# Masking, transposing and gating an expert's output per half of the rows

### Which function is being tuned?

```python
sx = jnp.einsum('bsh,ndh->bnsd', x, hl_w) + hl_b[None, :, None, :]
pad = sx == 0
...
scores = jnp.einsum('bnesd,bntd->bnest', q, k) * d ** 0.5 + causal
att = jax.nn.softmax(scores, axis=-1)
qkv = jnp.einsum('bnest,bntd->bnesd', att, v)
qkv = jnp.where(pad[:, :, None], 0.0, qkv)
out = jnp.transpose(qkv, (0, 1, 3, 2, 4)).reshape(b, nh, s, ne * d)
gs = jax.nn.softmax(jnp.einsum('bnsf,nef->bnse', out, gate_w) + gate_b[None, :, None, :], axis=-1)
mixed = jnp.einsum('bnsed,bnse->bnsd', out.reshape(b, nh, s, ne, d), gs)
```

### Which lines change?

The mask, the transposes' wait, and the gate matmuls of an expert become two jobs each, one for each half of the rows. The half with `c == 0` stands behind the first `oT` half of the expert's second pair, so that its mask moves from slot offset 29 to 15 of that pair, its transposes from 32 to 18 and its gate matmuls from 34 to 20; the half with `c == 1` keeps the slots of before. The gate logits of each half go to a ring buffer of their own and are added to `gl` by an add of their own.

```diff
@@ -72,9 +72,9 @@
 MIX_EXP, MIX_WEIGH, MIX_STORE = 1, 2, 8
 
 
-def MASK_AT(e):
-
-    return HEAD + (2 * e + 1) * STEPS + OT_AT[1] + 1
+def MASK_AT(e, c):
+
+    return HEAD + (2 * e + 1) * STEPS + OT_AT[c] + 1
 
 
 def maps_jobs(slot):
@@ -100,10 +100,11 @@
         if r == 0 and 0 <= q < PAIRS:
             jobs.append(("oT", q, c))
     for e in range(NE):
-        if slot == MASK_AT(e) + 3:
-            jobs += [("gT", e, c) for c in range(2)]
-        if slot == MASK_AT(e) + 5:
-            jobs.append(("gate", e))
+        for c in range(2):
+            if slot == MASK_AT(e, c) + 3:
+                jobs.append(("gT", e, c))
+            if slot == MASK_AT(e, c) + 5:
+                jobs.append(("gate", e, c))
     if s == Q_AT and p % 2 == 0 and p // 2 + 1 < NE:
         jobs += [("q", p // 2 + 1, c) for c in range(2)]
     return jobs
@@ -827,11 +828,13 @@
                             pool.wait_ge(mix_p, 2)
                             nc.gpsimd.tensor_tensor(expert(2), expert(2), expert(3), ALU.add).then_inc(mix_p, 1)
                         for e in range(NE) if maps is not None else []:
-                            if slot == MASK_AT(e):
-
-                                maps_taken(pool, ("oT", 2 * e + 1, 1))
-                                nc.gpsimd.tensor_tensor(expert(e), expert(e), pad[:, :].rearrange("p (t n d) -> p t n d", t=T, n=NH),
-                                                        ALU.mult).then_inc(masked, 1)
+                            for c in range(2):
+                                if slot == MASK_AT(e, c):
+
+                                    maps_taken(pool, ("oT", 2 * e + 1, c))
+                                    half = slice(HT * c, HT * (c + 1))
+                                    nc.gpsimd.tensor_tensor(expert(e)[:, half], expert(e)[:, half],
+                                                            pad[:, bank(c)].rearrange("p (t n d) -> p t n d", t=HT, n=NH), ALU.mult).then_inc(masked, 1)
                         for layer, name in units(slot, "pool"):
                             if layer == "opening":
                                 constants()
@@ -977,15 +980,15 @@
                         elif kind == "gT":
                             _, e, c = name
                             dst = open_maps(name)
-                            pe.wait_ge(masked, e + 1)
+                            pe.wait_ge(masked, 2 * e + c + 1)
                             transposes(dst, lambda t: outs[:, t, e, :, :].rearrange("p n d -> p (n d)"), half_tiles(c)).then_inc(m_ready, 1)
                         elif kind == "gate":
 
-                            e = name[1]
+                            _, e, c = name
                             dst = open_maps(name)
-                            maps_taken(pe, ("gT", e, 1))
-                            for t in range(T):
-                                last = nc.tensor.matmul(dst[:, t * NH * NE:(t + 1) * NH * NE], gT[:, cols(t)], w_gate[:, e, :], start=True, stop=True)
+                            maps_taken(pe, ("gT", e, c))
+                            for k, t in enumerate(half_tiles(c)):
+                                last = nc.tensor.matmul(dst[:, k * NH * NE:(k + 1) * NH * NE], gT[:, cols(t)], w_gate[:, e, :], start=True, stop=True)
                             last.then_inc(m_ready, 1)
                         elif kind == "oT":
                             _, p, c = name
@@ -1126,7 +1129,7 @@
                                                             src[:, :].rearrange("p (t n d) -> p t n d", t=HT, n=NH)[:, :, 2 * pair:2 * pair + 2, :], ACT.Copy)
                             last.then_inc(m_act, 1)
                         elif kind == "gT":
-                            if name[1] == 0 and name[2] == 0:
+                            if name[1:] == (0, 0):
                                 act.wait_ge(stored, 16)
                             nc.scalar.activation(gT[:, bank(name[2])], src[:, :], ACT.Copy).then_inc(m_act, 1)
                         elif kind == "fold":
@@ -1535,11 +1538,12 @@
                                 nc.vector.scalar_tensor_tensor(mz[:, g, :, 1], mrow[:, g, :, 0], -1.0, mz[:, g, :, 0],
                                                                ALU.mult, ALU.subtract).then_inc(mz_ready, 1)
                         elif kind == "gate":
-                            g2 = gl[:, :, :, :].rearrange("p t n e -> p t (n e)")
-                            add = b_gate[:, :].rearrange("p (o m) -> p o m", o=1).broadcast_to([P, T, NH * NE]) if name[1] == 0 else g2
-                            if name[1]:
-                                maps_taken(dve, ("gate", name[1] - 1))
-                            nc.vector.tensor_tensor(g2, src[:, 0:T * NH * NE].rearrange("p (t m) -> p t m", t=T), add, ALU.add).then_inc(m_vec, 1)
+                            _, e, c = name
+                            g2 = gl[:, HT * c:HT * (c + 1), :, :].rearrange("p t n e -> p t (n e)")
+                            add = b_gate[:, :].rearrange("p (o m) -> p o m", o=1).broadcast_to([P, HT, NH * NE]) if e == 0 else g2
+                            if e:
+                                maps_taken(dve, ("gate", e - 1, c))
+                            nc.vector.tensor_tensor(g2, src[:, 0:HT * NH * NE].rearrange("p (t m) -> p t m", t=HT), add, ALU.add).then_inc(m_vec, 1)
                         elif kind == "oT":
                             _, p, c = name
                             e, n0 = p // 2, 2 * (p % 2)
```

### Where does the old version spend its time?

One profiled execution on the slowest core, in us unless ns is written; L12 is line 12 of the kernel. 1 busy time (PEld: TensorE's weight loads), 2 busy tenths in 40 slices (PEclk: granted clock), 3 DMA queues, 4 the chain that ended last, 5 costly groups with the idle time before them and its releaser, 6 DMA issues. The chain is left out here.

```text
span 3801.7 us, 46980 instructions
## 1 busy us (share of the span) xinstructions
PE 2832.7 (75%) x14469; PEld 1712.4 (45%) x14488; DVE 2486.8 (65%) x7269; ACT 1500.6 (39%) x2960; POOL 1017.7 (27%) x868
## 2 busy tenths in 40 slices
PE   0045589877988698969886898779887998797334
PEld 0023445544545454544554455545454555454223
DVE  5646567757676757766775677586765465654788
ACT  0412235542455244524553345424552455354111
POOL 5444132224212321223211322242211000001455
PEclk9977779987999699979998899879997999798556
DMA  6444433225321424134323333252312120210220
GB/s 121 82 76 83 82 68 70 58 38 98 65 56 23 99 42 100 27 88 54 74 51 70 69 70 59 34 105 55 66 23 62 29 66 6 67 34 1 55 67 22
DMA packets 176536, 229.51 MB, mean 60 GB/s; under 512 B 41084, under 2 KB 132778, under 8 KB 176234
## 3 DMA queue, kind: packets, MB, share of 16 engines
q1 hardware_dynamic: 140256, 173.10, 16.4%
q0 software_dynamic: 23168, 47.49, 13.2%
q10 hardware_dynamic: 12810, 5.38, 0.5%
HBM read 137.76 MB, written 25.17 MB: 43 GB/s over the span
## 5 line engine op out<-in xcount | busy, mean ns | idle before, releaser
L1157 ACT ACTIVATE probs<-pc 128x512 f32<-128x512 f32 (+3 forms) x1536 | 730.2, 491 | 1072.8 <-PE acc L1023 571.1
L800 POOL DMA_INDIRECT feats<-table,idx x684 | 681.6, 996 | 1577.7 <-DVE agg L1464 1107.0
L967 PE MATMUL ring_m<-ks,qs 96*128 96x512 f32 (+3 forms) x1536 | 618.7, 436 | 179.1 <-DVE mrow L1525 64.1
L1521 DVE CUSTOM_DVE_ANT_0 ring_m<-ring_m,mask_max 128x128 f32<-128x128 f32 (+3 forms) x1024 | 497.2, 498 | 340.3 <-PE ring_m L967 314.0
L1007 PE MATMUL pc<-qs,ks 128*128 128x512 f32 (+3 forms) x1536 | 667.5, 444 | 60.6 <-ACT probs L1157 52.6
L1023 PE MATMUL acc<-probs,values 128*64 128x512 f32 (+3 forms) x3072 | 625.9, 531 | 0.0
L1525 DVE TENSOR_REDUCE mrow<-ring_m 128x1 f32<-128x512 f32 x512 | 350.9, 685 | 278.6 <-PE ring_m L967 253.6
L967 PEld LDWEIGHTS ring_m<-ks,qs 96*128 96x128 f32 x1536 | 319.6, 215 | 268.2 <-DVE mrow L1525 91.2
L1007 PEld LDWEIGHTS pc<-qs,ks 128*128 128x128 f32 x1536 | 298.8, 196 | 291.2 <-ACT probs L1157 199.1
L1023 PEld LDWEIGHTS acc<-probs,values 128*64 128x64 f32 x3072 | 195.2, 142 | 270.2 <-issue 217.3
L833 POOL TENSOR_TENSOR outs<-outs,pad 128x1024 f32<-128x1024 f32 x32 | 70.9, 2214 | 896.6 <-DVE outs L1556 896.5
(11 more groups left out here) (282 smaller groups left out, 4494.6 us busy)
## 6 DMA issues: line engine op xcount, KB each, us to landing
adj<-in_adj SPq DMA_DIRECT2D x128, 512.0 KB, 4.7
qs<-parts_h SPq DMA_DIRECT2D x192, 128.0 KB
qs<-probs SPq DMA_DIRECT2D x96, 128.0 KB
qs<-parts_l SPq DMA_DIRECT2D x96, 128.0 KB
feats<-table,idx POOLq DMA_INDIRECT x684, 5.1
x_d<-x SPq DMA_DIRECT2D x16, 512.0 KB, 4.1
ks<-parts_h SPq DMA_DIRECT2D x64, 128.0 KB, 2.5
x<-in_x SPq DMA_DIRECT2D x9, 512.0 KB, 5.0
```

The lines of the kernel that those rows point to most:

```text
L800: nc.gpsimd.indirect_dma_start((feats_odd if odd else feats)[h][:, slot - h * HALF[0], :], None, table[0:TROWS, :] if opening else table[: ...
L967: nc.tensor.matmul(dst[:, 0:w], qs[e % 2][0:96, n, cols(i)], ks[0:96, n, c * HALF_N:c * HALF_N + w], start=True, stop=True).then_inc(m_rea ...
L1157: nc.scalar.activation(probs[k % PROBS][:, 0:w], pc[k % 2][:, 0:w], ACT.Exp, scale=SCALE).then_inc(pr_ready, 1)
L1521: nc.vector.tensor_tensor_reduce(out=src[:, 0:w], in0=src[:, 0:w], in1=mask_max[:, HALF_N - w:], scale=1.0, scalar=-3.4e38, op0=ALU.add, o ...
```

### How long did it take before?

| what | value |
|---|---|
| time, median of 3 runs | 3797.86 us (3794.04 to 3806.89) |
| the profiled execution's own time | 3803.34 us |
| its span in the trace | 3801.7 us |
| TensorE busy | 2832.7 us, 75% |
| VectorE busy | 2486.8 us, 65% |
| ScalarE busy | 1500.6 us, 39% |
| GpSimd busy | 1017.7 us, 27% |
| the mask on GpSimd (line 833) | 32 instructions, 70.9 us |

### What did the forecast say?

One chain at each body's end, with no engine full, was taken to bound the kernel; 30 us off eight tails, less 1.4 us a body in the last pair, gave 19 us net and 3777 us, range 3762 to 3795.

### What happened to the run time?

Slower: a run takes 0.91% more time than it did.

The changed kernel took 3836.77 us, the median of four runs (3828.17 to 3846.59), beside 3802.38 us of the kernel before (four runs): 1.0091 times as long, with a 95% interval of 1.0066 to 1.0117. The traced execution took 3828.17 us, its span is 3826.6 us. Busy time hardly moved (TensorE 2837.8 us, VectorE 2466.9, ScalarE 1502.6, GpSimd 1025.8), so most of the added time is waiting.

The account below looks back on a forecast made before the run.

Parts of the forecast that it names:

- their work only changes its place: First three experts: a burst becomes two smaller ones, one more buffer turn and one more small add, counted as nothing.
- the chain of mask, transposes, copies and gate matmuls: End of each of eight attention bodies: 8.88 us chain, 3.8 us off each tail, 30 us over eight bodies.
- half of the moved TensorE work: Last pair of heads: of 2.75 us moved TensorE work, half hides in waits, half lengthens that stretch by 1.4 us.
- The rival that was named: GpSimd half mask behind gathers holds TensorE 10 us in each of six bodies: 3839 us; slower by over 0.3%, chance 0.08.

### Why was the prediction wrong?

The forecast was a gain of some 19 us, with 3777 us as the likeliest time (by its own terms, 19 us off 3797.86, it would be 3779); the kernel became 34 us slower, 3836.77 beside 3802.38. The program is a row of bodies with a barrier after each; eight of them do attention, and six of these also search for neighbours and gather them. A body takes four experts in turn, each in two pairs of heads; TensorE's jobs beside the attention itself share a ring of three buffers.

**The main cause: expert 2's first gate matmuls were put where their buffer was not free.** The prediction said of the first three experts that their work only changes its place, with one more buffer turn and one more small add, and counted that as nothing. That is the step that failed. TensorE takes its jobs in order, so one job that waits for a ring buffer holds all that stand behind it. In the second pair of expert 2, VectorE loads three registers for the neighbour search, for 1.9 us, before it takes the maximum whose buffer the new job needs. TensorE stood 1.83 us in each of the six bodies that search, and the sixteen products after it ran mostly at 1.2 GHz, in 3.31 to 3.66 us instead of 2.00. The four slots there took 11.1 us instead of 6.15. With this one job three slots later they took 6.57 us, and the kernel 0.9994 times the time before, where the whole change took 1.0091. By these ratios, of two series, this one placement is the whole of the loss; it is 25 of the 34 us by a second pair of kernels, of one series, that differ in it alone (both had the last half mask on VectorE), and 20 us by the changed kernel's trace, which has 1.83 us of stall and 1.3 to 1.7 us of slower products in each of the six bodies. In the seventh body, with the same jobs and no search, the same matmuls did not wait, the clock stayed at 2.4 GHz, and the four slots took 7.69 us. The lower clock came right behind the stall and was gone where the stall was; how much of the loss the clock is by itself was not tried.

The register load has a price in the Trainium skill, in "Runtime: NRT & Kernel Launch", section "Instruction fetch mechanics": about 200 ns a register, said of the loads that the runtime puts in. These are the kernel's own, and the trace has more for them: 0.30 us for the load, and 0.62 us a register with the two sequencer instructions that follow each, so three make the 1.9 us.

**The tail: shorter as forecast, and mostly given back.** The prediction took the chain of mask, transposes, copies and gate matmuls, 8.88 us, as what bounds the end of a body, and 3.8 us off it as gained in each of eight bodies. The tail shrank by 3.7 us. But in the six bodies with gathers the body ended with GpSimd's drain, an instruction before the barrier that ended 7.36 us (once 7.68) after GpSimd's last work, and before the change this lay almost wholly beneath the tail, ending only 0.6 us (once 0.9) after it. Shortening the tail could win only what the mask itself became shorter; the gap to the next body grew by 2.9 us, 17 us in six bodies. In the two bodies without gathers the gap did not grow. With the last half mask moved to VectorE, so that GpSimd is done early, the gap fell by 3.4 us in each of the six and the kernel from 1.0091 to 1.003 times the time before. Of the 53 us between forecast and result the stall and this drain account for some 42 (25 and 17); the rest was not taken apart.

**What held.** That about half of the moved TensorE work lengthens the last pair, 1.4 us a body as forecast, was measured as 1.1 us where the last expert alone was split, and 1.3 in the whole change. With both obstacles taken away the kernel is 13 us faster than before, 0.9965: the kind of gain that was forecast, at two thirds of its size, and with the last half mask on another engine than the prediction had it.

**The rival that was named was not the one that came.** The slower outcome was to come from half masks behind gathers on GpSimd; that its 3839 us lie near the measured 3836.77 is a coincidence. Expert 0's half mask did run right behind the gathers, within 0.1 us of their end, but TensorE waited for GpSimd's masks only 17.3 us in all, 2.15 us in each of the eight tails and 0.15 us once elsewhere, as this view of the mask's line shows:

```profile
who waited for it (us, times):
  PE ring_m L862: 17.3, 9
```

### What carries over to other kernels?

A job moved on an in-order engine has to be costed where it lands: which buffer it takes, who frees that buffer, and what that engine does just then; a register load on the freeing engine counts as work, though no engine shows busy. A chain that ends last is not the only thing that ends late: before shortening it, look up when every engine reaches the barrier, drains included, and gain no more than the distance to the second. A split that is harmless at one place (the last expert alone: 0.9987 times the time before, 0.9974 to 1.0) can cost far more at another.

### What did the runs show of the hardware?

GpSimd's drain at the end of a block lasted until 7.36 or 7.68 us after its last instruction in bodies with indirect gathers, and until 0.07 us after it in bodies without. It was the same with the last gather 22 to 25 us back and, where the last half mask had moved to VectorE, with it 10 us back; so its length does not come from gathers still under way at a fixed time behind their issue. What it does wait for was not tried; only that it goes with the bodies that search and gather is shown.

A mask on GpSimd held VectorE: an instruction on 128x8 elements that takes 0.17 us otherwise took 2.12 us beside the whole mask and 1.15 us beside the half, each time as long as the mask, in seven of the eight tails of either kernel (in the eighth VectorE ran nothing then). These are rows of the timelines before and after, each time the same operation beside a mask and later by itself:

```profile
1639.51 2.12 DVE L1291 SCALAR_TENSOR_TENSOR ry<-ra,ry 128x8 f32<-128x8 f32 x1
...
1642.06 0.17 DVE L1291 SCALAR_TENSOR_TENSOR ry<-ra,ry 128x8 f32<-128x8 f32 x1
```

```profile
1654.18 1.15 DVE L1294 SCALAR_TENSOR_TENSOR ry<-ra,ry 128x8 f32<-128x8 f32 x1
...
1655.76 0.17 DVE L1294 SCALAR_TENSOR_TENSOR ry<-ra,ry 128x8 f32<-128x8 f32 x1
```

The Trainium skill, "SBUF — State Buffer", section "SBUF: two separate sides", has the two engines share a pair of ports that one of them holds for a whole instruction; the trace agrees. The mask's own time does not quite halve: 2.12 us for 1024 elements a row, 1.15 for 512.
